# Attention laid out with the newest key tile's scores over the oldest's, query chunks copied by ScalarE inside the loop, down-weight sums at every fifth step, and two weight loads at other ring steps

## The chip, the cores and the metric

One Trainium2 chip, eight cores, each running the same program on its own half of a sequence; four cores make a die. The metric is device time in microseconds of the slowest core. In the text PE is TensorE's matmul, PEld its weight load, DVE VectorE, ACT ScalarE, POOL GpSimd and SP SyncE.

## The reference, cut to what matters

```
x = x + attention(layernorm(x))     # 4 sequences of 4096 tokens, 2048 features, 16 query heads, 4 key/value heads of 128
x = x + ffn(layernorm(x))           # 5632 inner features, ternary weights, silu(gate) * up

attention: scores = q k^T / sqrt(128)
           mask   = (key <= query) & ((key < 4) | (key >= query - 255))     # a window of 256 keys and 4 sink keys
           attn   = softmax over the masked keys;  out = attn v, then the output projection wo
```

A query tile of 128 tokens meets three key tiles of 128 (called oldest, middle, newest below) and the four sink keys. In the oldest tile only keys above the diagonal are in the window, in the newest only those on or below it: of each column pair of these two tiles exactly one is valid.

## The kernel before, in words

Each core works on 2048 tokens, in stages: layer norm with keys and values; 64 query chunks (one head, 512 tokens); attention; output projection and second layer norm; then twice (a span of 1024 tokens each) the gate and up products and the down product, whose 2x2 block products are formed from sums of blocks (seven products in place of eight).

**The attention loop.** `NSTEP` steps, written out in full for each engine by hand, in the same order of steps on all of them; nothing but semaphores holds the engines together. Step `n` holds the head pair `p = n`; two pairs make one iteration `it` (one query tile, one key/value head, four query heads), 128 pairs and 64 iterations in all. Each engine works strictly in its own order. In step `n`:

- PE: `scores(n)` (two products of 392 columns, 3 x 128 keys and 2 x 4 sink columns; line 547 with a mask product on line 545 for the first three query tiles, else line 550, and on even steps a mask product of 264 columns, line 556), on even steps `values` of an earlier iteration (three products of 512 columns, line 580, and the sinks' with 4 rows of weights, line 582), `prob_transposes(n-2)` (eight products of 128 columns, line 569), and then a filler: a whole query chunk or half of one (`q_half`, line 509, eight products of 512 columns), or half an output-projection block (`o_half`, line 525).
- DVE: `q_evacuate` of a finished chunk (line 784), on odd pairs two mask additions in PSUM (line 801), `maxima(n)` (line 804), `normalise(n-1)` (lines 810, 812, 817: clamp, reciprocal, and a diagonal matrix for each head), and at fixed steps parts of `d_sum` (lines 748 to 756), which sums the down weights for later.
- ACT: on even steps `ao_copy` (line 1143), then `pt_copy(n-2)` (line 1130) and two `exponentials(n)` (line 1136, each followed by a read of the accumulated sum).

`q_at(n)` gives PE's query filler and `q_done(n)` the chunk that is copied out: before, a whole chunk a step in steps 0 to 15 (chunks 8 to 23), then a half a step in steps 16 to 95 (24 to 63). All these chunks share PSUM bank 7, so the first half of a chunk waits (line 505) for the copy of the one before. Steps 96 to 101 have no filler; output halves fill steps 102 to 129, and there each block waits for `o_add` (DVE, line 825) of the one before.

`d_step(u)` gives the step of unit `u` (20 units in the loop, four sums each, two in each of the next two steps): every fourth step for the first fourteen, every sixth afterwards. POOL's queue is one list in fixed order: the raw down weights `d_load(u)`, which wait until unit `u-2` has been stored, stand between the query weights `wq_load(head)`; near the end `d_load(13)` stands directly ahead of `wq_load(13)`, which itself waits until chunk 47 is done (its buffer is head 11's). Head 13's first chunk is chunk 49.

**The down stage.** In each span 154 ring steps of eight products (line 694) each take 256 KB from a ring of ten buffers, which SP loads (`ring_load`, line 1343) from sums in memory; a load waits until its buffer is free. POOL stores results with adding (`store`, line 414) and, in the first span, loads the second span's first three weight tiles (`w_load(1, 0..2)`, 1 MB each, line 1468) once 11, 50 and 61 ring steps of the second half are done. Each such tile is summed by DVE (`w_sums`, lines 901 to 906) ahead of its use; one tile's products take 56 matmuls of 512 columns.

Of the kernel before, what the change touches and what calls it, by code (L numbers as in the profile page):

```python
# [12 lines left out]
F16 = mybir.dt.float16  # L13
AF = mybir.ActivationFunctionType
# [17 lines left out]
NMASK = 4  # L32
# [8 lines left out]
MK_N = 3 * SC_N + 2 * KT  # L41
# [7 lines left out]
def _make_mask(core):  # L49
    h = core % 2  # L50
    base = h * TOK
    qg = base + (128 * np.arange(NQI))[:, None, None] + \
        np.arange(128)[None, :, None]
    kb = 128 * np.arange(NQI)[:, None, None] + np.arange(384)[None, None, :]
    if h == 1:
        kg = np.where(kb < HALO, 1792 + kb, base + (kb - HALO))
        valid = np.ones(np.broadcast_shapes(qg.shape, kb.shape), dtype=bool)
    else:
        kg = np.where(kb < HALO, 0, base + (kb - HALO))
        valid = np.broadcast_to(kb >= HALO,  # L60
                                np.broadcast_shapes(qg.shape, kb.shape))
    ok = valid & (kg <= qg) & ((kg < SINK) | (kg >= qg - 255))
    m = np.full((NQI, 128, 388), NEG, dtype=np.float32)
    m[:, :, :384] = np.where(ok, 0.0, NEG)
    for qi in range(NQI):
        for j in range(SINK):
            if h == 0 and (128 * qi) <= (HALO + j) < (128 * qi + 384):
                continue
            qcol = base + 128 * qi + np.arange(128)
            m[qi, :, 384 + j] = np.where(j <= qcol, 0.0, NEG)  # L70

    w = np.full((NMASK, 128, SC_N), NEG, dtype=np.float32)
    for s, col in enumerate((0, KT, 2 * KT)):
        w[:, :, col:col + 128] = m[:NMASK, :, 128 * s:128 * s + 128]
    w[:, :, 128:KT] = m[:NMASK, :, 384:388]
    return np.ascontiguousarray(np.concatenate(
        [w[0], w[1], w[2], w[3, :, 0:KT], w[3, :, SC_N - KT:SC_N]], axis=1))
# [28 lines left out]
def build_nc():  # L106
# [5 lines left out]
    dmask = nc.dram_tensor("mask", [128, MK_N], F32, kind="ExternalInput").ap()  # L112
    dwqt = nc.dram_tensor("wqt", [16, 128, DC, 128], F32, kind="ExternalInput").ap()
# [55 lines left out]
    exb = [sb(f"ex_{i}", 12352 + 1568 * i, [128, 2, 392], F16) for i in range(2)]  # L169
    dgb = [sb(f"dg_{i}", 15488 + 512 * i, [128, 2, 128], F16) for i in range(2)]  # L170
    ptb = [sb(f"pt_{i}", 19584 + 4096 * i, [128, 4, 4, 128], F16) for i in range(2)]
# [88 lines left out]
    t_q, v_q = sem("t_q"), sem("v_q")  # L260
    t_s, v_m, a_exp = sem("t_s"), sem("v_m"), sem("a_exp")
    v_add = sem("v_add")
# [63 lines left out]
    NSTEP = NPR + 3  # L326

    def q_at(n):

        if n < 16:  # L330
            return 8 + n, (0, 1)
        if n < 96:
            return 24 + (n - 16) // 2, (n % 2,)
        return None

    def q_done(n):

        if 1 <= n <= 16:
            return 7 + n
        if 16 < n <= 96 and n % 2 == 0:  # L340
            return 24 + (n - 18) // 2
        return None

    O_FIRST, O_IN = 102, 14
# [17 lines left out]
    st_den = [stats[:, 8 + 2 * i:10 + 2 * i] for i in range(2)]  # L362
# [6 lines left out]
    def d_step(u):  # L369
        return 8 + 4 * u if u < 7 else 12 + 4 * u if u < 14 else 68 + 6 * (u - 14)  # L370
# [71 lines left out]
    def _(pe):  # L442
# [56 lines left out]
        def q_half(n, half):  # L499
            head, g = q_head(n)  # L500
            s = wq_slot(head)
            if half == 0:
                pe.wait_ge(m_wq[s], 16 * wq_uses(head))
                if n >= 8:
                    pe.wait_ge(v_q, n)
                elif n >= 2:
                    pe.wait_ge(v_q, n - 1)
# [22 lines left out]
        def scores(p):  # L530
            it, hp = divmod(p, 2)
            kv, qi = divmod(it, NQI)
            if p == 0:
                pe.wait_ge(a_v, NBT)
                pe.wait_ge(a_k, 20)
                pe.wait_ge(m_mask, 32)
            for e in range(2):
                n, head = 2 * p + e, 4 * kv + 2 * hp + e
                s = ph(2 * (p % 2) + e)
                pe.wait_ge(v_q, q_index(head, qi // 4) + 1)  # L540
# [3 lines left out]
                if qi < NMASK - 1:  # L544
                    pe.matmul(s[:, 0:SC_N], lhsT=idb, rhs=mkb[:, SC_N * qi:SC_N * qi + SC_N],
                              start=True, stop=False, skip_group_check=True)
                    k = pe.matmul(s[:, 0:SC_N], lhsT=q, rhs=keys[:, 0:SC_N],  # L547
                                  start=False, stop=True, skip_group_check=True)
                else:
                    k = pe.matmul(s[:, 0:SC_N], lhsT=q, rhs=keys[:, 0:SC_N],  # L550
                                  start=True, stop=hp == 1, skip_group_check=True)
                if qi >= NMASK - 1 and hp == 0:


                    cut = bass.AP(s.tensor, s.offset, [[1024, 128], [SC_N - KT, 2], [1, KT]])
                    k = pe.matmul(cut, lhsT=idb, rhs=mkb[:, 3 * SC_N:MK_N].rearrange(
                        "p (b k) -> p b k", b=2), start=False, stop=True, skip_group_check=True)
            k.then_inc(t_s, 1)

        def prob_transposes(p):  # L560

            pe.wait_ge(v_pr, 2 * (p + 1))
            if p >= 1:
                pe.wait_ge(a_pt, p)

            for s, col in enumerate((0, KT, 2 * KT, 128)):
                for e in range(2):
                    c = 256 * s + 128 * e
                    k = pe.matmul(pbt[2][:, c:c + 128], lhsT=exb[p % 2][:, e, col:col + 128],  # L569
# [3 lines left out]

        def values(it):
            kv, qi = divmod(it, NQI)
            pe.wait_ge(a_pt, 2 * (it + 1))
            if it >= 1:
                pe.wait_ge(a_ao, it)
            for s in range(3):
                pe.matmul(ph(6), lhsT=vt[:, kv, qi + s, :], rhs=ptb[it % 2][:, s, :, :],  # L580
                          start=(s == 0), stop=False)
            pe.matmul(ph(6), lhsT=vs[0:4, kv, :], rhs=ptb[it % 2][0:4, 3, :, :],  # L582
                      start=False, stop=True).then_inc(t_pv, 1)
# [4 lines left out]
        for n in range(NSTEP):  # L588
            if n < NPR:
                scores(n)  # L590
            if n >= 4 and n % 2 == 0:
                values((n - 4) // 2)
# [138 lines left out]
    def _(dve):  # L731
# [56 lines left out]
        def masked(p):  # L788

            return sum(1 for k in range(p + 1) if (k // 2) % NQI >= NMASK - 1 and k % 2 == 1)  # L790

        def maxima(p):
            qi, hp = (p // 2) % NQI, p % 2
            dve.wait_ge(t_s, p + 1)
            if qi >= NMASK - 1 and hp == 1:
                for e in range(2):


                    s = pbt[p % 2]
# [765 lines left out]
```

## Time and profile before

| | |
|---|---|
| runs, median (lowest to highest of 3) | 2499.14 us (2483.08 to 2503.61) |
| the profiled execution, its time | 2482.64 us |
| its span on the slowest core (core 3), fastest core | 2480.7 us, 2473.8 us |
| busy: PE, DVE, ACT, POOL | 2403.9, 1328.4, 779.8, 165.0 us |
| attention loop, first score to the last values' copy | 221.58 to 671.80 us |
| first span's gate/up, its down stage, second span's | 857 to 1391, 1391 to 1673, from 1673 us |

The span is the time from the first to the last instruction; the execution's time has 1.9 us more around it. A line number is that of the kernel before. A matmul of 512 columns shows a duration of 379 ns, but one starts every 0.213 us, since they are pipelined: 0.166 us of each is latency behind the next one's start.

### The profile page before, as it was taken

To read this page: it belongs to the slowest core of one execution; us is meant where nothing else is said; L and a number is where in the kernel's file an instruction comes from. 1 tells how busy PE (TensorE), PEld (TensorE's weight loads), DVE (VectorE), ACT (ScalarE), POOL (GpSimd) and SP (SyncE) were. 2 spreads that over 40 slices of the span, in tenths; PEclk is the share of its full clock that TensorE was granted. 3 is DMA by queue.
4 is the path that set the end of the run, shared out by engine and by line. 5 is a ranking of instruction groups with operands and counts; after the bars stand their busy time and mean duration, and the time that the engine had idled before them with its cause. 6 is when DMAs were issued, how large, how long until landed. Compare 5 with 4: busy or idle time off the path is not lost.

```text
span 2480.7 us, 35935 instructions; the slowest of 8 cores (2473.8 to 2480.7 us)
## 1 busy us (share of the span) xinstructions
PE 2403.9 (97%) x12264; PEld 1130.0 (46%) x12264; DVE 1328.4 (54%) x2462; ACT 779.8 (31%) x1407; POOL 165.0 (7%) x240
## 2 busy tenths in 40 slices
PE   4999999999999999999999999999999999999998
PEld 2544455454444444444444444434444444444443
DVE  4432577777633566666665612136656566671212
ACT  2332577778632333232323100003232323310000
POOL 0000000000000000100000001011000000000101
PEclk8999999999999999999999999999999999999999
DMA  9420455776345598888884469885555444446885
GB/s 219 131 67 1 97 127 112 143 149 151 121 152 185 156 173 175 163 171 160 168 167 87 128 170 202 214 196 87 90 90 91 86 85 86 85 124 170 191 232 107
DMA packets 148664, 341.55 MB, mean 138 GB/s; under 512 B 17924, under 2 KB 57348, under 8 KB 142084
## 3 DMA queue, kind: packets, MB, share of 16 engines
q0 software_dynamic: 46048, 155.64, 38.8%
q1 hardware_dynamic: 100328, 179.42, 23.1%
q10 hardware_dynamic: 2112, 4.19, 0.5%
q8 instruction: 105, 1.72, 0.3%
q14 instruction: 71, 0.58, 0.1%
HBM read 396.26 MB, written 78.12 MB: 191 GB/s over the span
## 4 chain that ended last, share of the span: by engine, by line
PE 91%; DMA 3%; DVE 2%; issue 2%; ACT 1%; DVEq 0%; POOLq 0%; POOL 0%; ACTq 0%; SPq 0%
PE pb L620 43%; PE pb L694 20%; PE pb L509 8%; PE pb L525 8%; PE pb L481 3%; PE pb L569 2%; DMA dring<-dnsums 2%; PE pb L468 2%; PE pb L580 1%; PE pb L550 1%; PE pb L706 1%; PE pb L582 1%; ACT xg L1084 1%; DMA wvt_sb<-wvt 1%; DVE xnst L775 1%
## 5 line engine op out<-in xcount | busy, mean ns | idle before, releaser
L620 PE MATMUL pb<-xh,wraw 128*128 128x512 f16 x2816 | 636.7, 379 | 0.0
L620 PE MATMUL pb<-xh,wsum 128*128 128x512 f16 x2112 | 484.9, 379 | 2.2 <-DVE x1t L825 1.2
L620 PEld LDWEIGHTS pb<-xh,wraw 128*128 128x128 f16 x2816 | 275.5, 98 | 332.0
L620 PEld LDWEIGHTS pb<-xh,wsum 128*128 128x128 f16 x2112 | 206.5, 98 | 251.9 <-issue 3.1
L694 PE MATMUL pb<-dring,h 128*128 128x512 f16 x1408 | 305.8, 379 | 4.0 <-DVE h L951 4.0
L509 PE MATMUL pb<-xg,wqb 128*128 128x512 f16 x1024 | 236.8, 379 | 6.2 <-DVE qao L784 4.8
L525 PE MATMUL pb<-wot,qao 128*128 128x512 f16 x1024 | 227.7, 379 | 0.8 <-ACT qao L1143 0.8
L694 PE MATMUL pb<-dring,hs 128*128 128x512 f16 x968 | 214.7, 383 | 10.6 <-DMA dring<-dnsums 10.5
L694 PEld LDWEIGHTS pb<-dring,h 128*128 128x128 f16 x1408 | 137.5, 98 | 170.7 <-issue 4.9
L1209 ACT COPY ev<-pb 128x512 f32<-128x512 f32 x88 | 51.6, 586 | 407.2 <-PE pb L620 394.5
L925 DVE TENSOR_TENSOR ev<-ev,ev 128x512 f32<-128x512 f32 x88 | 60.9, 692 | 207.6 <-ACT ev L1221 207.6
L1136 ACT ACTIVATE ex<-pb,stats 128x392 f16<-128x392 f32 x256 | 148.6, 588 | 31.3 <-DVE stats L804 31.0
L694 PEld LDWEIGHTS pb<-dring,hs 128*128 128x128 f16 x968 | 95.0, 99 | 128.5 <-issue 17.9
L525 PEld LDWEIGHTS pb<-wot,qao 128*128 128x128 f16 x1024 | 98.4, 98 | 112.2 <-issue 1.1
L509 PEld LDWEIGHTS pb<-xg,wqb 128*128 128x128 f16 x1024 | 95.4, 98 | 108.3 <-issue 10.0
L1130 ACT CAST pt<-pb 128x1024 f16<-128x1024 f32 x128 | 129.7, 1013 | 44.4 <-PE pb L569 44.4
L804 DVE TENSOR_REDUCE stats<-pb 128x2 f32<-128x784 f32 x128 | 123.9, 968 | 15.3 <-PE pb L547 9.9
L1239 ACT COPY dnp<-pb 128x512 f32<-128x512 f32 x16 | 8.2, 599 | 313.4 <-PE pb L694 313.4
L825 DVE TENSOR_TENSOR x1t<-pb,x1t 128x512 f32<-128x512 f32 x64 | 43.9, 689 | 99.5 <-PE pb L525 99.5
L940 DVE TENSOR_TENSOR ev<-ev,pb 128x512 f32<-128x512 f32 x88 | 60.5, 688 | 56.5 <-PE pb L620 56.2
L947 DVE TENSOR_TENSOR ev<-ev,pb 128x512 f32<-128x512 f32 x88 | 60.5, 688 | 49.1 <-PE pb L620 44.3
L784 DVE TENSOR_SCALAR qao<-pb 128x512 f16<-128x512 f32 x64 | 44.0, 687 | 78.0 <-PE pb L509 78.0
(119 smaller groups left out, 2366.9 us busy)
## 6 DMA issues: line engine op xcount, KB each, us to landing
dring<-dnsums SPq DMA_DIRECT2D x297, 256.0 KB, 4.5
wraw<-gt POOLq DMA_DIRECT2D x44, 1024.0 KB, 9.1
wraw<-ut POOLq DMA_DIRECT2D x44, 1024.0 KB, 9.1
draw<-dnt POOLq DMA_DIRECT2D x44, 512.0 KB, 9.8
dnsums<-dsum SPq DMA_DIRECT2D x44, 512.0 KB, 7.2
dnsums<-draw SPq DMA_DIRECT2D x44, 384.0 KB, 6.1
xb<-xo SPq DMA_DIRECT2D x16, 1024.0 KB, 7.0
x1t<-xo SPq DMA_DIRECT2D x16, 1024.0 KB, 6.9
```

Of the source, the lines that this page charges most:

```text
L481: k = pe.matmul(ph(4 + hc % 2)[:, 0:ng], lhsT=wkt_sb[:, hc, dc, :], rhs=x[:, dc, :], start=(dc == 0), stop=(dc == DC - 1))
L509: k = pe.matmul(ph(q_bank(n)), lhsT=wqb[s][:, dc, :], rhs=xg[g][:, dc, :], start=(dc == 0), stop=(dc == DC - 1))
L525: i = pe.matmul(ph(o_bank(m)), lhsT=qao[:, t, hh, :], rhs=wot_sb[k][:, hh, :], start=(hh == 0), stop=(hh == NH - 1))
L620: i = pe.matmul(ph(bank), lhsT=w[:, c, :], rhs=x[:, :, c, :], start=(first and c == 0), stop=(c == 7), skip_group_check=True)
L694: i = pe.matmul(ph(banks[tp]), lhsT=h[:, c, 128 * tp:128 * tp + 128], rhs=dring[ring_slot(r)][:, k, :], start=(first and c == 0), stop=(c ...
L804: dve.reduce_max(st_neg[p % 2], pbt[p % 2].rearrange("p (e k) -> p e k", e=2)[:, :, 0:SC_N], AX.X, negate=True).then_inc(v_m, 1)
L925: dve.tensor_add(y67, p1, y67).then_inc(v_sum5, 1)
L940: dve.tensor_add(y6, y6, ph(Z)).then_inc(v_sum5, 1)
L947: dve.tensor_add(p1, p1, ph(Y)).then_inc(v_sum5, 1)
L1130: act.copy(ptb[it % 2][:, :, 2 * hp:2 * hp + 2, :], pbt[2].rearrange("p (s e q) -> p s e q", s=4, e=2)).then_inc(a_pt, 1)
L1136: act.activation(exb[p % 2][:, e, 0:SC_N], ph(2 * (p % 2) + e)[:, 0:SC_N], AF.Exp, bias=st_neg[p % 2][:, e:e + 1], accum_out=st_sum[p % 2] ...
L1209: act.copy(ev_y6[m], ph(Y)).then_inc(a_sn, 1)
```

## The change

1. **Scores.** The mask products on line 556 and DVE's mask additions go. `overlay(p)` copies the newest tile's scores over the oldest's where the key is on or below the diagonal (a predicated copy in PSUM, 2 x 128 columns), so maxima and exponentials run over 260 columns in place of 392.
2. **Transposes.** Four products in place of eight. ACT writes middle and overlaid tile; `triangles(it)` (DVE, one instruction with 1024 results) splits the overlaid tile into oldest and newest by two 0/1 masks.
3. **Sinks.** The four heads' sink probabilities are collected in one tile, transposed by one 128-column product an iteration, copied by ACT, and multiplied by four products of 128 columns with 128 rows of weights, zero but for the sinks.
4. **Normalising.** No clamp of its own; both diagonals in one instruction, the sink columns in another.
5. **Order.** `values` move to odd steps and one step later, with `ao_copy`; query chunks: a whole one a step for steps 0 to 11, halves in 12 to 99, copied by ACT (ahead of `pt_copy`, but behind `ao_copy`); output halves from step 104.
6. **Down sums** at `8 + 5u`.
7. **Weight loads** of the second span's second and third tile after 70 and 77 ring steps, both ahead of the last four stores.

```diff
-        if n < 16:
+        if n < 12:
             return 8 + n, (0, 1)
-        if n < 96:
-            return 24 + (n - 16) // 2, (n % 2,)
+        if n < 100:
+            return 20 + (n - 12) // 2, (n % 2,)
...
-    O_FIRST, O_IN = 102, 14
+    O_FIRST, O_IN = 104, 14
...
     def d_step(u):
-        return 8 + 4 * u if u < 7 else 12 + 4 * u if u < 14 else 68 + 6 * (u - 14)
+        return 8 + 5 * u
...
-            for s, col in enumerate((0, KT, 2 * KT, 128)):
+            for s, col in enumerate((KT, 0)):
...
+            pe.matmul(ph(6)[:, 0:128], lhsT=exs[it % 2].rearrange("p h s -> p (h s)"), rhs=idh,
+                      start=True, stop=True).then_inc(t_sk, 1)
...
+            for h in range(4):
+                pe.matmul(ph(6)[:, 128 * h:128 * h + 128], lhsT=vz[:, kv, h, :], rhs=pts[it % 2],
+                          start=False, stop=False, skip_group_check=True)
...
+            if n >= 4 and n % 2 == 0 and (n - 4) // 2 < NIT:
+                sink_transpose((n - 4) // 2)
...
+            dve.copy_predicated(
+                out=s[:, :, 0:128],
+                mask=tri[:, 0, :].bitcast(U16).unsqueeze(1).to_broadcast([128, 2, 128]),
+                data=s[:, :, 2 * KT:2 * KT + 128]).then_inc(v_cp, 1)
...
+            dve.scalar_tensor_tensor(dgb[i], rec.to_broadcast([128, 2, 128]), 1e9,
+                                     idh.unsqueeze(1).to_broadcast([128, 2, 128]),
+                                     ALU.min, ALU.mult).then_inc(v_pr, 1)
...
+            dve.tensor_mul(b[:, 1:3], b[:, 3, :, :].unsqueeze(1).to_broadcast([128, 2, 4, 128]),
+                           tri[:, 1:3, :].unsqueeze(2).to_broadcast([128, 2, 4, 128])
+                           ).then_inc(v_pm, 1)
...
             if n < NPR:
+                overlay(n)
+            if 1 <= n <= NPR:
+                reciprocals(n - 1)
+            if n < NPR:
                 maxima(n)
             if 1 <= n <= NPR:
                 normalise(n - 1)
+            if n >= 3 and n % 2 == 1 and (n - 3) // 2 < NIT:
+                triangles((n - 3) // 2)
...
+            act.activation(qao[:, 4 * g:4 * g + 4, head, :],
+                           ph(q_bank(n)).rearrange("p (t q) -> p t q", t=4),
+                           AF.Copy, scale=QSCALE).then_inc(a_q, 1)
...
-            if n >= 4 and n % 2 == 0 and (n - 4) // 2 < NIT:
-                ao_copy((n - 4) // 2)
+            if n >= 5 and n % 2 == 1 and (n - 5) // 2 < NIT:
+                ao_copy((n - 5) // 2)
+            if q_done(n) is not None:
+                q_evacuate(q_done(n))
             if 0 <= n - 2 < NPR:
                 pt_copy(n - 2)
+            if n >= 4 and n % 2 == 0 and (n - 4) // 2 < NIT:
+                sink_copy((n - 4) // 2)
...
-                    pool.wait_ge(t_dg, 77 + (11, 50, 61)[(e - 16) // 4])
-                    w_load(1, (e - 16) // 4)
+                    pool.wait_ge(t_dg, 77 + 11)
+                    w_load(1, 0)
+                if sp == 0 and e == 28:
+
+                    pool.wait_ge(t_dg, 77 + 70)
+                    w_load(1, 1)
+                    pool.wait_ge(t_dg, 154)
+                    w_load(1, 2)
```

## Rows read from the trace of the kernel before

**Rows 1.** The page's chain that ended last, by engine
```profile
PE 91%; DMA 3%; DVE 2%; issue 2%; ACT 1%; DVEq 0%; POOLq 0%; POOL 0%; ACTq 0%; SPq 0%
```

**Rows 2.** Busy time by stretch: loop steps 0-15, 16-95, 96-101, 102 on
```profile
221.58:300.82 79.24, 77.63 (x447) 38.33 (x446) 42.11 (x110) 37.88 (x85) 3.17 (x6) 1.00 0.31 64
300.82:562.72 261.90, 257.29 (x1694) 135.18 (x1693) 200.45 (x573) 197.55 (x436) 18.07 (x32) 1.00 0.67 133
562.72:577.06 14.34, 11.30 (x85) 5.50 (x84) 11.00 (x36) 13.07 (x31) 1.43 (x2) 1.00 0.97 248
577.06:671.80 94.74, 90.45 (x587) 45.71 (x587) 72.51 (x199) 75.66 (x157) 2.22 (x6) 1.00 0.37 100
```
Columns: stretch, its length, busy us (instructions) of PE, PEld, DVE, ACT and POOL, granted clock, DMA share, GB/s.

**Rows 3.** The timeline (start us, us, engine, line) of steps 42 and 43
```profile
385.63 0.33 PE L550 MATMUL pb<-kf,qao 128*128 128x392 f16 x1
...
386.93 0.38 PE L582 MATMUL pb<-pt,vs 4*128 4x512 f16 x1
387.10 0.68 DVE L784 TENSOR_SCALAR qao<-pb 128x512 f16<-128x512 f32 x1
387.24 0.62 PE L569 MATMUL pb<-dg,ex 128*128 128x128 f16 x8
...
387.93 1.89 PE L509 MATMUL pb<-xg,wqb 128*128 128x512 f16 x8
...
389.66 0.49 PE L550 MATMUL pb<-kf,qao 128*128 128x392 f16 x2
...
389.99 0.61 PE L569 MATMUL pb<-dg,ex 128*128 128x128 f16 x8
...
390.69 1.01 ACT L1130 CAST pt<-pb 128x1024 f16<-128x1024 f32 x1 [0.34 <-PE pb L569]
```

**Rows 4.** Groups by line and shape, VectorE (busy us, mean ns of one, idle before)
```profile
L801 DVE TENSOR_TENSOR pb<-pb,mk 128x264 f32<-128x264 f32 x104 | 40.4, 435 | 26.8 <-PE pb L550 26.7
L804 DVE TENSOR_REDUCE stats<-pb 128x2 f32<-128x784 f32 x128 | 123.9, 968 | 15.3 <-PE pb L547 9.9
L812 DVE RECIPROCAL stats<-stats 128x2 f32<-128x2 f32 x128 | 21.2, 166 | 13.9 <-DVE stats L810 0.9
L901 DVE TENSOR_TENSOR wsum<-wraw 128x1024 f16<-128x1024 f16 x88 | 60.3, 685 | 0.6 <-DMA wraw<-gt 0.6
L937 DVE SCALAR_TENSOR_TENSOR h<-ev,us_sb,ev 128x512 f16<-128x512 f32 x44 | 32.6, 742 | 0.0
L756 DVE TENSOR_TENSOR dsum<-draw,dsum 128x512 f16<-128x512 f16 x44 | 18.7, 425 | 4.6
L825 DVE TENSOR_TENSOR x1t<-pb,x1t 128x512 f32<-128x512 f32 x64 | 43.9, 689 | 99.5 <-PE pb L525 99.5
```

**Rows 5.** Groups by line and shape, ScalarE
```profile
L1136 ACT ACTIVATE ex<-pb,stats 128x392 f16<-128x392 f32 x256 | 148.6, 588 | 31.3 <-DVE stats L804 31.0
L1130 ACT CAST pt<-pb 128x1024 f16<-128x1024 f32 x128 | 129.7, 1013 | 44.4 <-PE pb L569 44.4
L1143 ACT CAST qao<-pb 128x512 f16<-128x512 f32 x64 | 37.5, 586 | 48.2 <-PE pb L582 47.9
...
L1136 ACT ACT_TABLE_LOAD x1 | 1.3, 1283 | 28.8 <-DVE stats L804 28.8
```

**Rows 6.** The chain that ended last, in order of time, around head 13's weights
```profile
442.32 10.28 DMA dnsums<-dsum
...
459.14 8.89 DMA wqb<-wqt
```

**Rows 7.** Waits of PE, 1640 to 1680 us (total, times, longest)
```profile
PE pb L694 <- DMA dring<-dnsums: 6.0, 3, 3.7
```

**Rows 8.** The timeline of POOL and PE, 1636 to 1675 us
```profile
1636.69 0.73 POOL L1468 DMA_DIRECT2D wraw<-gt  x1 [3.68 <-PE pb L694]
...
1658.03 15.13 PE L694 MATMUL pb<-dring,hs 128*128 128x512 f16 x56 [3.65 <-DMA dring<-dnsums]
```

**Rows 9.** Busy time by stretch, end of the first down stage (columns as rows 2)
```profile
1660.00:1670.00 10.00, 10.00 (x39) 4.11 (x38) 0.00 (x0) 0.00 (x0) 0.00 (x0) 0.80 0.70 178
```

More of the change, by code:

```diff
@@ L31 @@
 NQI = 16
-NMASK = 4
+NMASK = 3
 NIT = NKV * NQI
@@ L50, in _make_mask, with _make_tri @@
     h = core % 2
[L51 to L77, printed above, removed]
+    w = np.zeros((NMASK, 128, SC_N), dtype=np.float32)
+    w[:, :, SC_N - KT:SC_N - KT + SINK] = 0.0
+    if h == 0:
+        i = np.arange(128)[:, None]
+        for qi in range(NMASK):
+            for s, col in enumerate((0, KT, 2 * KT)):
+                if qi + s < 2:
+                    w[qi, :, col:col + 128] = NEG
+            w[qi, :, 128:KT] = np.where(np.arange(SINK)[None, :] <= 128 * qi + i - 256, 0.0, NEG)
+    return np.ascontiguousarray(np.concatenate(list(w), axis=1))
+def _make_tri():
+    r, c = np.arange(128)[:, None], np.arange(128)[None, :]
+    return np.ascontiguousarray(np.stack([c <= r, r > c, r <= c], axis=1).astype(np.float32))
 def _prep_lhsT(w, oc):
@@ L572, in prob_transposes, with sink_transpose @@
             k.then_inc(t_pt, 1)
+        def sink_transpose(it):
+            pe.wait_ge(v_sx, 2 * (it + 1))
+            if it >= 1:
+                pe.wait_ge(a_ao, it)
+            pe.matmul(ph(6)[:, 0:128], lhsT=exs[it % 2].rearrange("p h s -> p (h s)"), rhs=idh,
+                      start=True, stop=True).then_inc(t_sk, 1)
         def values(it):
             kv, qi = divmod(it, NQI)
+            if it == 0:
+                pe.wait_ge(a_vz, 4)
+            pe.wait_ge(a_sk, it + 1)
             pe.wait_ge(a_pt, 2 * (it + 1))
[L577 to L583, printed above, removed]
+            pe.matmul(ph(6), lhsT=vt[:, kv, qi + 1, :], rhs=ptb[it % 2][:, 0, :, :],
+                      start=True, stop=False, skip_group_check=True)
+            for h in range(4):
+                pe.matmul(ph(6)[:, 128 * h:128 * h + 128], lhsT=vz[:, kv, h, :], rhs=pts[it % 2],
+                          start=False, stop=False, skip_group_check=True)
+            pe.wait_ge(v_pm, it + 1)
+            pe.matmul(ph(6), lhsT=vt[:, kv, qi, :], rhs=ptb[it % 2][:, 1, :, :],
+                      start=False, stop=False, skip_group_check=True)
+            pe.matmul(ph(6), lhsT=vt[:, kv, qi + 2, :], rhs=ptb[it % 2][:, 2, :, :],
+                      start=False, stop=True, skip_group_check=True).then_inc(t_pv, 1)
         for n in range(8):
@@ L590, in _ @@
                 scores(n)
-            if n >= 4 and n % 2 == 0:
-                values((n - 4) // 2)
+            if n >= 5 and n % 2 == 1:
+                values((n - 5) // 2)
             if 0 <= n - 2 < NPR:
                 prob_transposes(n - 2)
+            if n >= 4 and n % 2 == 0 and (n - 4) // 2 < NIT:
+                sink_transpose((n - 4) // 2)
             if q_at(n):
@@ L850, in _ @@
         dve.tensor_scalar_mul(us_sb, us_sb, HSCALE).then_inc(v_us, 1)
-        dve.wait_ge(m_mask, 32)
-        for n in range(7):
+        dve.wait_ge(m_mask, 48)
+        for n in range(0, 8, 2):
             q_evacuate(n)
         for n in range(NSTEP + 1):
-            if n == 0:
-                q_evacuate(7)
-            if q_done(n) is not None:
-                q_evacuate(q_done(n))
             if o_done(n) is not None:
@@ L1123, in _, with q_evacuate, sink_values @@
                 k_copies((i - 3) // 4)
+        def q_evacuate(n):
+            head, g = q_head(n)
+            act.wait_ge(t_q, n + 1)
+            act.activation(qao[:, 4 * g:4 * g + 4, head, :],
+                           ph(q_bank(n)).rearrange("p (t q) -> p t q", t=4),
+                           AF.Copy, scale=QSCALE).then_inc(a_q, 1)
+        def sink_values():
+            act.wait_ge(p_vz, 1)
+            for h in range(4):
+                act.copy(vz[32 * h:32 * h + SINK, :, h, :], vs[0:SINK]).then_inc(a_vz, 1)
         def pt_copy(p):
@@ L1415, in _ @@
         pool.dma_start(out=mkb, in_=dmask).then_inc(m_mask, 16)
+        pool.dma_start(out=tri, in_=dtri).then_inc(m_mask, 16)
+        pool.memset(vz, 0.0).then_inc(p_vz, 1)
+        pool.memset(exs[0], 0.0).then_inc(p_vz, 1)
+        pool.memset(exs[1], 0.0).then_inc(p_vz, 1)
         wq_load(4)
```

122 lines of the change are left out of this document (69 added, 53 removed).

## The prediction

> **What bounds the kernel now.** I read first the chain that ended last: 91% of it lies on PE [rows 1], so PE's work and its pauses are the time. Then the attention loop in four stretches, split where the filler changes [rows 2]: 16 steps with a whole query chunk (79.2 us), 80 with half a chunk (261.9), 6 with nothing (14.3), and the rest with output halves (94.7), 450.2 in all. DVE and ACT are busy some three quarters of the second stretch, so neither is the bound there, but both sit in the loop that feeds PE.
>
> The timeline of one iteration shows how a step is made up [rows 3]. The even step lasts from 385.63 to 389.66, 4.03 us; the odd one is 0.33 of scores (389.66 to 389.99), then eight transposes (8 x 0.057, from 387.24 to about 387.70) and eight filler products of 0.213, 1.72. Columns at 2.4 GHz explain 3.53 us of the even step: 784 scores, 528 mask, 2048 values, 1024 transposes, 4096 filler. The rest is in two places. The sinks' product starts at 386.93 and runs 0.213, yet the transposes start only at 387.24: 0.1 us lost behind it, and as much ahead of it. And the filler starts at 387.93 though the transposes were through by 387.70: it waits for DVE's chunk copy, 387.10 + 0.68 = 387.78, and starts 0.15 later. From these rows come three delays that I use below: 0.166 us from a matmul's last start to its end (379 - 213 ns), 0.09 from there to ACT (389.99 + 0.61 = 390.60, copy at 390.69), 0.15 from a copy's end to PE.
>
> The second place to look is the first down stage: PE waits 6.0 us for the ring near its end [rows 7], right after the 1 MB weight load of 1636.69, and the last 56 products then take 15.1 us [rows 8], where 56 x 0.213 + 0.17 = 12.1: the granted clock there is 0.80 in the mean [rows 9], between the levels of 1.2 and 2.4 GHz. That corner costs 6.0 + 3.0 = 9.0 us.
>
> **The change, part by part: columns.** An iteration has 1568 + 528 + 2048 + 2048 = 6192 columns before and 1568 + 1024 + 128 + 2048 = 4768 after (twelve iterations carry 1568 of mask either way, and lose 896). Together 52 x 1424 + 12 x 896 = 84,800, or 35.3 us. The four-row product's 0.2 us, 64 times, goes as well: 12.8 us, as all sinks' weights now have 128 rows. That is what PE could gain; what matters is what it then waits for.
>
> **Half-chunk steps (12 to 99).** PE's odd step is 0.33 scores, 0.87 values (3 x 0.213 + 4 x 0.057), 0.23 transposes, 1.73 filler: 3.16 us, no wait in it. The even step has only 0.33 + 0.23 + 0.06 = 0.62 ahead of its filler, since the values have left it. The chunk copy cannot keep up with that: 0.166 + 0.09, 0.586 on ACT (512 columns, as line 1143's [rows 5]), 0.15 back: 1.0 us after the step's start. So PE pauses some 0.4 us in each even step. ACT comes to the copy no sooner: in the odd step `ao_copy` starts at 0.33 + 0.87 + 0.26 = 1.46, `pt_copy` 0.55 later (both queued), the exponentials at 2.5; one takes 588 ns with 392 columns, about 480 with 260 (132 columns at the 0.834 ns that lines 1130 and 1143 give: 1013 - 586 over 512), and the pair blocks ACT for 0.92, until 3.42, while the chunk ends at 3.16 + 0.26 = 3.42. A tie: any further delay on ACT goes straight to PE. The copy's price lies between 0 (if it found cover) and 0.6; I take 0.41. Period: 3.16 + 0.62 + 0.41 + 1.73 = 5.92, against 261.9 / 40 = 6.55. 44 iterations: 260.5, and 2.0 for six masked odd steps of 0.33: 262.5.
>
> DVE must fit into 5.92. Per step: overlay 0.43 (no predicated copy in the trace; nearest is line 801, 264 columns in PSUM in 435 ns; from the other side twice that, 0.87), maxima over 520 columns 968 - 264 x 1.025 = 0.70 (slope from lines 801 and 804), reciprocal 0.17, the diagonals 742 - 256 x 1.025 = 0.48 (line 937; at most 0.74), sinks 0.22 (742 - 504 x 1.025); per iteration triangles 0.685 (line 901, same count of f16 results; 1.21 if it ran at line 801's rate) and down sums 2/5 of 4 x 0.42 = 0.67 [rows 4]. Sum 2 x 2.00 + 1.36 = 5.36: hidden, with 0.56 to spare. At all upper ends it is 7.28.
>
> **Whole-chunk steps (0 to 11).** A chunk is copied in every step, 3.46 us of filler behind it. Without values 1.0 + 3.46 = 4.45. But in odd steps from 5 on the copy stands behind `ao_copy`: 1.46 + 0.55 + 0.59 + 0.15 = 2.75, and the step lasts 6.2 (6.5 in step 5 with its masks). Eight at 4.45, one at 6.5, three at 6.2: 60.7 us for 12 chunks. Four chunks fewer than before are done here.
>
> **Steps without filler.** Four in place of six. The loop from exponentials over reciprocal and maxima to the next exponentials is 1.03 + 0.1 + 0.17 + 0.70 + 0.1 = 2.1, I take 2.2 each: 8.8 for 14.3.
>
> **Output steps.** The even step again lacks the values' cover: `o_add` is 0.26 + 0.69 + 0.15 = 1.1 after the step's start, so 1.1 + 1.73 + 3.16 = 6.0; DVE has 5.36 - 0.67 + 2 x 0.69 (add and statistics) = 6.07, rows that overlap a little. 14 x 6.1 = 86 for 94.7.
>
> **Head 13's weights.** Before, the sums of unit 11 landed at 442.32 + 10.28 = 452.6, well ahead of chunk 47's end, which released `wq_load(13)`: 459.14 + 8.89 = 468.03 [rows 6]; PE waited about 1 us. With one unit in five steps unit 11 is summed in steps 64 and 65, two steps before chunk 47 ends instead of five. Counting from that end: sums done at -4.8, stored 7 to 10 us later, so `d_load(13)`, ahead in POOL's list, goes out at +3 to +6, and the query weights behind it land 9 to 11 later, at +12 to +17, while chunk 49's products want them at 5.9 + 1.0 = +6.9. A wait of 5 to 10; I take 8, with bounds 3 and 14 (clock loss as in rows 9 included). The other units get more room, not less.
>
> Loop: 60.7 + 262.5 + 8 + 8.8 + 86 = 426.0, for 450.2: 24.2 us less.
>
> **Weight loads.** After 70 ring steps every ring load has been issued (they run ten ahead of 77), so the ring's waits near the end go: -9.0. The load of tile 1 goes out 7 x 1.71 = 12 us before the stage's end and takes some 9 to 15; DVE has eight results of 0.69 us to finish before its sums, some 6 us after the end, and tile 2's come one tile of products (56 x 0.213 = 12 us) after the stage's end, for a load issued at that end. Hidden; without that cover some 5 us a tile. The load after 11 steps stays.
>
> **Sum.** 24.2 + 9.0 = 33.2; 2482.6 - 33.2 = 2449.4 for an execution like the profiled one. The median of the runs lies 16.5 us (0.7%) above that execution; after runs can sit at either level, so I put the time between: 2456.
>
> **One rule weighed.** The chunk copy becomes an activation. Line 1136's first one shows a table load of 1.28 us [rows 5], and there is no second one in the loop, though the second layer norm's Identity runs between exponentials. The Trainium skill (ScalarE: Activation LUTs, on table sets) says that the tables hold one set at a time and that cheap functions such as copy and identity are filler in every set; by that, the sum stays. A copy outside the set would be rival D.
>
> **The rivals.** A: the copies find cover after all (ACT earlier than the tie): 44 x 0.41 and some 2 us of the early steps less, 2429. For it: ties resolve either way; against: 0.62 us of cover is short of 1.0. B, the slower side: DVE becomes the bound, at the overlay in PSUM. It begins to bind at 5.92 us per iteration, eats the whole gain at about 6.5 (33 us over 58 iterations), and at 7.28 costs 44 x 1.36 + 14 x 1.9 = 86: 2535. For it: predicated copy and broadcast operands have no row; against: each has a neighbour that fits. C: transfers take the gain back: head 13 at 14 in place of 8, its clock loss 3 more, and the moved loads make PE wait at the second span's start for what the ring saved, 9: 2467. For it: POOL's fixed order; against: some 6 us of slack at the sums. D: the copy switches tables, 2 x 1.28 for 56 chunks: 144 us, 2593. That the change does not do what it says I count with C.
>
> **Chances.** Forecast 0.64 (own range 2436 to 2462), A 0.12, B 0.07, C 0.15, D 0.02. About 1% is what a measurement can tell from no change: 2457.8 on the profiled execution's level. Faster by more: 0.12 and most of the forecast's, 0.59: 0.71. Within: 0.05 and C: 0.20. Slower: B, D: 0.09. The range 2428 to 2490 holds forecast, A and C, at the profiled execution's level or the median's.
>
> **What would show it.** Right: even half-chunk steps of 2.7 to 2.8 us with a PE wait of 0.3 to 0.5 for line `q_evacuate` on ACT, odd ones of 3.1 to 3.2; odd steps 5 to 11 above 6; a wait for wqb of several us at step 70; no wait for the ring near the first down stage's end; no PE wait in the second span's first tiles. Wrong: DVE with no idle time in the loop (B), an overlay above 0.6 us, table loads in the loop (D), a loop outside 415 to 440 us.

## The result and the profile after

The changed kernel takes 0.9918 of the time of the kernel before (95% interval 0.9895 to 0.994): 0.8% less, some 20 us of 2501.88. The forecast was 33 us on one level (2482.6 to 2449.4) and 43 against the median, 1.3 to 1.7%. The sign was right; the gain was less than two thirds of what was forecast, and just under the 1% that the prediction took as the bound of a clear change.

In some executions of either kernel two or four cores run the stage ahead of the loop at a lower clock and reach the loop some 20 us late, core 5 of the profile below among them (at 241.18 us), so everything below counts from the loop's start.

PE carries the chain as before, a little less of it [rows 1]:

```profile
PE 89%; ACT 3%; DVE 3%; DMA 3%; issue 2%; DVEq 0%; SPq 0%; POOL 0%; ACTq 0%; POOLq 0%
```

The loop by stretch answers to [rows 2]: steps 0 to 11, 12 to 99, 100 to 103, and 104 on. First the slowest core, core 5 (columns as there):

```profile
241.18:301.69 60.51, 55.08 (x301) 26.80 (x300) 23.56 (x66) 28.35 (x79) 2.11 (x4) 1.00 0.30 51
301.69:571.26 269.57, 254.43 (x1618) 134.90 (x1616) 194.11 (x552) 189.07 (x571) 17.86 (x32) 0.99 0.64 129
571.26:579.08 7.82, 5.67 (x46) 3.18 (x44) 7.17 (x22) 6.13 (x20) 2.69 (x4) 1.00 0.54 123
579.08:685.04 105.96, 79.09 (x486) 40.44 (x485) 68.85 (x177) 56.25 (x161) 2.22 (x6) 0.90 0.50 130
```

and the fastest, core 2, second and fourth stretch alone:

```profile
280.90:542.76 261.86, 253.08 (x1618) 134.52 (x1617) 194.06 (x552) 188.75 (x571) 18.59 (x34) 1.00 0.62 135
...
551.49:651.17 99.68, 79.29 (x486) 40.48 (x485) 68.33 (x176) 55.60 (x159) 2.22 (x6) 0.92 0.48 130
```

| us | before, core 3 | forecast | after, core 5 | after, core 2 |
|---|---|---|---|---|
| steps 0 to 11 | | 60.7 | 60.5 | 60.5 |
| steps 12 to 99, wait for head 13 with them | | 270.5 | 269.6 | 261.9 |
| steps 100 to 103 | | 8.8 | 7.8 | 8.7 |
| steps 104 on | | 86 | 106.0 | 99.7 |
| loop | 450.2 | 426.0 | 443.9 | 430.8 |
| behind the loop | 1808.9 | 1799.9 | 1795.5 | 1795.4 |

On core 5 four of the five terms came out within 0.2 to 4.4 us. A single one is 20 us off: the output steps, where PE is busy for only 79.1 of the 106.0 us. Core 2 seems to have nearly the whole forecast gain (19.4 in the loop, 13.5 behind it), but by chance: it is set here against core 3 of the kernel before, the slowest, and one term's surplus hides another's loss. Against core 2 of the kernel before (448.0 and 1806.3 us) it gains 17.2 and 10.9.

The timeline of steps 47 and 48 on core 5 (PE and the copy alone; [rows 3] had the kernel before):

```profile
405.36 0.49 PE L548 MATMUL pb<-kf,qao 128*128 128x392 f16 x2
...
406.79 1.89 PE L510 MATMUL pb<-xg,wqb 128*128 128x512 f16 x8
...
408.51 0.49 PE L548 MATMUL pb<-kf,qao 128*128 128x392 f16 x2
...
408.77 0.60 ACT L1152 ACTIVATE qao<-pb 128x512 f16<-128x512 f32 x1
...
409.51 1.89 PE L510 MATMUL pb<-xg,wqb 128*128 128x512 f16 x8 [0.23 <-ACT qao L1152]
...
411.24 0.49 PE L548 MATMUL pb<-kf,qao 128*128 128x392 f16 x2
```

The odd step is 408.51 - 405.36 = 3.15 us, the even one 2.73. The copy starts 0.26 after the even step's start, and the filler 1.00 after it. The groups of VectorE in the loop, by line and shape [rows 4]:

```profile
L808 DVE TENSOR_REDUCE stats<-pb 128x2 f32<-128x520 f32 x128 | 89.6, 700 | 4.8 <-DVE pb L800 0.4
L800 DVE COPY_PREDICATED pb<-tri,pb 128x256 f32<-128x256 uint16 x128 | 54.5, 426 | 91.6 <-PE pb L548 89.9
L822 DVE SCALAR_TENSOR_TENSOR dg<-stats,idh 128x256 f16<-128x256 f32 x128 | 53.1, 415 | 0.2 <-DVE stats L813 0.2
L837 DVE TENSOR_TENSOR pt<-pt,tri 128x1024 f16<-128x1024 f16 x64 | 44.3, 692 | 25.4 <-ACT pt L1166 24.5
L829 DVE SCALAR_TENSOR_TENSOR exs<-stats,ex 128x8 f16<-128x8 f32 x128 | 20.4, 159 | 0.0
```

and of ScalarE [rows 5]:

```profile
L1176 ACT ACTIVATE ex<-pb,stats 128x260 f16<-128x260 f32 x256 | 121.4, 484 | 59.0 <-DVE stats L808 58.9
...
L1152 ACT ACTIVATE qao<-pb 128x512 f16<-128x512 f32 x57 | 34.1, 599 | 18.1 <-PE pb L510 17.9
...
L1176 ACT ACT_TABLE_LOAD x1 | 1.3, 1283 | 1.4 <-DVE stats L808 1.4
```

The waits of PE in core 5's loop (total, times, longest) name what is left; head 13's is the answer to [rows 6]:

```profile
PE pb L526 <- DVE x1t L847: 25.4, 13, 20.2
PE pb L510 <- ACT qao L1152: 13.4, 44, 1.1
PE pb L510 <- DMA wqb<-wqt: 7.1, 1, 7.1
```

The first line holds the 20 us: one wait of 20.2 in step 106 (24.4 us long on this core, 17.9 to 24.4 on all eight). VectorE can't add the first residual tile, since the tile isn't there. Where it was, in the timeline:

```profile
574.34 0.56 POOL L1454 DMA_DIRECT2D draw<-dnt  x1 [15.01 <-DMA dnsums<-dsum]
...
574.89 2.15 POOL L1502 DMA_DIRECT2D wot<-wot  x3
...
575.17 0.49 SPq L1323 DMA_DIRECT2D dnsums<-dsum  x1
...
575.75 1.27 SPq L1332 DMA_DIRECT2D x1t<-xo  x2
...
606.39 0.69 DVE L847 TENSOR_TENSOR x1t<-pb,x1t 128x512 f32<-128x512 f32 x1 [19.14 <-DMA x1t<-xo]
...
607.23 3.57 PE L526 MATMUL pb<-wot,qao 128*128 128x512 f16 x8 [20.24 <-DVE x1t L847]
```

SP sends the tile's load (line 1332) only behind unit 18's store (line 1323), which goes out 0.6 us earlier; and from 0.9 us before it POOL sends three output-weight loads of 1 MB. These three stand in POOL's list behind unit 19's raw load (line 1454), which had itself waited 15.01 us for a store. The DMA issues of this stretch (number, KB each, median us to landing), after:

```profile
wot<-wot POOLq DMA_DIRECT2D x3, 1024.0 KB, 21.2
x1t<-xo SPq DMA_DIRECT2D x2, 1024.0 KB, 31.4
```

and in the kernel before, from 560 us:

```profile
x1t<-xo SPq DMA_DIRECT2D x2, 1024.0 KB, 12.3
wot<-wot POOLq DMA_DIRECT2D x2, 1024.0 KB, 21.4
```

The rows for x1t are medians of two loads, of which the first is the tile in question. Shortest, median and longest of the two, after and before:

```profile
DMA to landing us min/median/max: 30.5/31.4/32.4
DMA to landing us min/median/max: 8.9/12.3/15.7
```

In the kernel before the first load went out at 562.96 and its tile was first used at 585.2: 22.2 us of room for a landing of 8.9. Now VectorE is ready for it at 606.39 - 19.14 = 587.25: 11.5 us of room for a landing of 30.5. So 10.7 us of room went and 21.6 of landing came, and 13.3 had been to spare: 19.0, VectorE's wait. Over the cores this load lands in 6.0 to 9.2 us before and 24.2 to 30.5 after.

The first down stage's end ([rows 7 to 9]) on core 5, POOL and PE:

```profile
1661.27 0.74 POOL L1520 DMA_DIRECT2D wraw<-ut  x1 [0.29 <-issue]
1673.36 0.74 POOL L1520 DMA_DIRECT2D wraw<-gt  x1 [11.35 <-PE pb L702]
...
1653.61 19.16 PE L702 MATMUL pb<-dring,hs 128*128 128x512 f16 x88
1672.60 1.89 PE L628 MATMUL pb<-xh,wsum 128*128 128x512 f16 x8
```

No wait stands on these rows: 88 products take 88 x 0.213 + 0.17 = 18.9 at the full clock, 19.16 measured, and the second span's first products follow at once.

### The profile page after: what moved, and what is told of

Same layout as the page of the kernel before. It is cut to its first block, busy times and chain, and to the rows that moved or that the text cites. A ratio compares the mean times of both kernels' runs of the same rounds, so it can differ in the third digit from the quotient of the medians.

```text
span 2480.5 us, 35641 instructions; the slowest of 8 cores (2446.6 to 2480.5 us)
## 1 busy us (share of the span) xinstructions
PE 2385.7 (96%) x11904; PEld 1119.2 (45%) x11904; DVE 1294.1 (52%) x2362; ACT 739.3 (30%) x1535; POOL 167.7 (7%) x244
## 4 chain that ended last, share of the span: by engine, by line
PE 89%; ACT 3%; DVE 3%; DMA 3%; issue 2%; DVEq 0%; SPq 0%; POOL 0%; ACTq 0%; POOLq 0%
PE pb L628 43%; PE pb L702 21%; PE pb L526 9%; PE pb L510 6%; PE pb L469 3%; PE pb L482 3%; DMA x1t<-xo 1%; DVE stats L808 1%; ACT ex L1176 1%; ACT qao L1152 1%; ACT pt L1166 1%; PE pb L548 1%; PE pb L714 1%; PE pb L454 1%; DMA wvt_sb<-wvt 0%
## 5 line engine op out<-in xcount | busy, mean ns | idle before, releaser
L510 PE MATMUL pb<-xg,wqb 128*128 128x512 f16 x1024 | 242.1, 384 | 20.6 <-ACT qao L1152 13.4
L1257 ACT COPY ev<-pb 128x512 f32<-128x512 f32 x88 | 51.6, 586 | 392.6 <-PE pb L628 354.6
L1176 ACT ACTIVATE ex<-pb,stats 128x260 f16<-128x260 f32 x256 | 121.4, 484 | 59.0 <-DVE stats L808 58.9
L800 DVE COPY_PREDICATED pb<-tri,pb 128x256 f32<-128x256 uint16 x128 | 54.5, 426 | 91.6 <-PE pb L548 89.9
L808 DVE TENSOR_REDUCE stats<-pb 128x2 f32<-128x520 f32 x128 | 89.6, 700 | 4.8 <-DVE pb L800 0.4
L964 DVE TENSOR_TENSOR ev<-ev,pb 128x512 f32<-128x512 f32 x88 | 60.5, 687 | 56.4 <-PE pb L628 56.4
L1269 ACT COPY ev<-pb 128x512 f32<-128x512 f32 x88 | 51.6, 587 | 100.9 <-PE pb L628 100.9
```

Of the source, the lines that this page charges most:

```text
L510: k = pe.matmul(ph(q_bank(n)), lhsT=wqb[s][:, dc, :], rhs=xg[g][:, dc, :], start=(dc == 0), stop=(dc == DC - 1))
L800: dve.copy_predicated(out=s[:, :, 0:128], mask=tri[:, 0, :].bitcast(U16).unsqueeze(1).to_broadcast([128, 2, 128]), data=s[:, :, 2 * KT:2 * ...
L808: dve.reduce_max(st_neg[p % 2], s[:, :, 0:SX], AX.X, negate=True).then_inc(v_m, 1)
L964: dve.tensor_add(y6, y6, ph(Z)).then_inc(v_sum5, 1)
L1176: act.activation(exb[p % 2][:, e, :], ph(2 * (p % 2) + e)[:, 0:SX], AF.Exp, bias=st_neg[p % 2][:, e:e + 1], accum_out=st_sum[p % 2][:, e:e ...
```

## The experiments

The theory after reading this: the prices and the steps' shapes hold, and two transfers at fixed places in a queue eat part of the gain, the first residual tile (14 to 20 us) and head 13's weights (1 to 8). The rivals: the new copy by ScalarE or the down sums' spacing costs it, or the moved weight loads.

A loop is counted below as in the table, to the last values' copy (e9's expectation counts 1.0 us less). A mean loop is that of the eight cores in the profiled execution: 448.8 us in the kernel before, 437.4 in the changed one.

**The residual tile's load ahead of unit 18's store (e1).** The chunk that has to be through first is then the 62nd, not the 64th.

```diff
-        for u in range(19):
+        for u in range(18):
             d_store(u)
...
-        sp_.wait_ge(t_q, 64)
+        sp_.wait_ge(t_q, 62)
         x1_in(0)
+        d_store(18)
+        sp_.wait_ge(t_q, 64)
         x1_in(1)
```

> The changed kernel with one order changed on SP: the load of the first residual tile (x1_in(0)) is issued when chunk 61 is done, ahead of the store of unit 18, so some 17 us earlier and ahead of POOL's last three output-weight loads. Theory (the missing gain is PE's wait for that tile, 14 to 20 us at the first output block's add): the wait falls below 3 us, step 106 from 24 to about 3 us, every core's span by 14 to 20 us, undisturbed cores to 2428 to 2445, the ratio to the kernel before to 0.983 to 0.986. Rival 1 (the loss is the lower clock of some cores in the first stage, which no edit here touches): the wait goes but the ratio stays near 0.992. Rival 2 (the DMA engines are simply full then, whatever the order): the wait only shrinks by some 4 us or moves to the second tile's add.

Measured: 0.9887 (0.9813 to 0.9961). The gain is smaller than expected, and the interval still holds the changed kernel's 0.9918; the effect shows in the waits and the loop. The mean loop is 423.9 us, 13.5 less, and on core 5 432.1 for 443.9. PE's wait for the tile is at most 1.4 us. On five cores step 106 falls to 3.5 us; on cores 3, 5 and 7 it still has 10.3 to 11.7, as the next transfer is late there: PE's timeline in step 106 on core 5.

```profile
572.56 0.58 PE L561 MATMUL pb<-dg,ex 128*128 128x128 f16 x4 [5.82 <-DVE dg L822]
574.61 3.51 PE L526 MATMUL pb<-wot,qao 128*128 128x512 f16 x8 [1.35 <-DVE x1t L847]
```

VectorE stands still for 7.2 us ahead of a down sum that waits for unit 19's raw load, with the diagonals behind it; and after that pause eight products take 3.51 in place of 1.89 us.

**Head 13's weights ahead of unit 13's raw load (e2).**

```diff
-        d_load(13)
         wq_load(13)
+        d_load(13)
```

> The changed kernel with wq_load(13) ahead of d_load(13) in POOL's list. Theory (the wait of 8 us at step 70 comes from that order): the load goes out when chunk 47 ends, lands 9 us later for a use at 6.9, so step 70 falls from 10.95 to some 5 us or less, and the loop is 6 us shorter; the wait at step 106 stays. Rival (the load is late because the DMA engines are full): step 70 stays above 9 us.

Measured: 0.9897 (0.9797 to 0.9998). Step 70 falls from 10.95 to 6.0 us on the slowest core, and from 7.6 to 4.8 in the mean of the cores; PE still waits 2.9 for these weights there, since the load's buffer comes free only with chunk 47. Step 106 stays at 23.1. The mean loop is 435.2 us, 2.2 less, where 6 had been expected.

**The down sums at their old steps (e3).**

```diff
-        return 8 + 5 * u
+        return 8 + 4 * u if u < 7 else 12 + 4 * u if u < 14 else 68 + 6 * (u - 14)
```

> The changed kernel with the down sums at the steps of the kernel before (every fourth, then every sixth). Theory (the even spacing makes both waits late in the loop, as it pushes units 11 and 17 to 19 to later steps): step 70 at 4 to 6 us in place of 10.95, the wait at step 106 below 3 us in place of 20, perhaps 2 us of new waits of DVE for a store near step 62; ratio 0.980 to 0.985. Rival (the waits come from the faster loop alone, spacing has no part): step 106 keeps 10 us or more of wait.

Measured: 0.996 (0.9916 to 1.0005), a miss: I had expected a gain over the changed kernel. The tile's wait does go (PE waits at most 0.9 us for it), yet the waits of the slowest core show others in its place, PE's:

```profile
PE pb L561 <- DVE dg L822: 25.7, 7, 8.2
```

and, behind them, VectorE's:

```profile
DVE dsum L756 <- DMA draw<-dnt: 31.9, 5, 9.6
```

At every fourth step a unit has 4 x 2.94 = 11.8 us where it had 13.1 before, and its raw load no longer lands in time: steps 23, 31, 55 and 63 take 9 to 13 us on this core. The mean loop is 447.9 us, hardly less than the 448.8 of the kernel before. So the even spacing, which I had booked as harmless, is what lets the shorter loop pay at all; its price is the later units at the end.

**The weight loads at their old places (e4), and the new places alone in the kernel before (e5).**

```diff
-                if sp == 0 and e == 16:
-                    pool.wait_ge(t_dg, 77 + 11)
-                    w_load(1, 0)
-                if sp == 0 and e == 28:
-                    pool.wait_ge(t_dg, 77 + 70)
-                    w_load(1, 1)
-                    pool.wait_ge(t_dg, 154)
-                    w_load(1, 2)
+                if sp == 0 and e in (16, 20, 24):
+                    pool.wait_ge(t_dg, 77 + (11, 50, 61)[(e - 16) // 4])
+                    w_load(1, (e - 16) // 4)
```

> The changed kernel with the two weight loads back at ring steps 50 and 61. Theory (they made PE wait for the ring near the end of the first down stage, and the slower clock after it): ring waits of 5 to 10 us per core come back there, the stage is 6 to 10 us longer, ratio 0.995 to 0.997. Rival (the move only shifted the wait to the second span's first tiles): stage longer but the second span's start shorter by as much, ratio unchanged at 0.992.

> The kernel before with nothing but the new places of the two weight loads. Theory (the move alone buys what the prediction gave it): TensorE's waits for the ring at the end of the first down stage go (before 3 to 6 us on one core, five such waits on all), the loop is as before (449 us, no step touched), and the time falls by 5 to 12 us: a ratio of 0.995 to 0.998. Rival (the later loads are only awaited at the start of the second span): ring waits gone, but 5 to 9 us of TensorE waiting for w there, ratio 0.999 to 1.002.

Measured: e4 0.9961 (0.9916 to 1.0006), e5 0.9959 (0.9913 to 1.0005). The waits of PE between 1560 and 1760 us, in e4 on core 2:

```profile
PE pb L702 <- DMA dring<-dnsums: 6.1, 5, 2.3
```

and in e5 on its slowest core (one other core has 2.0 us, six have none):

```profile
PE pb L694 <- DMA dring<-dnsums: 1.8, 1, 1.8
```

The kernel before has 3.9 to 10.3 us there by core. Behind the loop the median core takes 1806.4 us in the kernel before, 1795.5 in the changed one, 1805.4 in e4 and 1798.4 in e5, whose mean loop is that of the kernel before (448.9). The theory fits both, and the rival (PE waits for the moved weights) has nothing in either trace; each interval alone just touches 1.

**Both repairs (e6).** The diffs of e1 and e2 together.

> The changed kernel with both repairs, the first residual tile's load ahead of the store of unit 18 and head 13's weights ahead of unit 13's raw load. Theory (the two waits are separate and add up): step 70 falls from 10.95 to 6 us or less, step 106 from 24.4 to at most 12 (what remains there is VectorE's wait for unit 19's raw load), the loop on a core with the earlier clock is 422 to 427 us, and the ratio to the kernel before 0.982 to 0.987. Rival (what one transfer gains the next one loses, the queue being full): the loop stays at 431 us or above, with a new wait of 5 us or more at another step, and the ratio is 0.987 to 0.990 as with either repair alone.

Measured: 2447.27 us, 0.9808 (0.9727 to 0.9888). The two add up: the mean loop is 419.2 us, 18.2 less than the changed kernel's, where e1 had taken off 13.5 and e2 2.2. The slowest core's loop is 427.4 us, the forecast 426.0; cores 1 and 2, which have next to no wait for a transfer, take 414.9 and 415.2, of which some 84.4 from step 104 on, where I had forecast 86. What the slowest core still waits for:

```profile
PE pb L510 <- ACT qao L1152: 13.5, 44, 1.1
PE pb L561 <- DVE dg L822: 7.7, 2, 6.3
PE pb L526 <- DVE x1t L847: 6.5, 13, 1.4
PE pb L510 <- DMA wqb<-wqt: 2.6, 1, 2.6
```

**Late issue or slow landing? (e8)** The order of the changed kernel kept, the last two weight loads held on POOL.

```diff
+                if (g, i) == (3, 0):
+                    pool.wait_ge(m_x2[0], 16)
```

> The changed kernel with its order of loads kept, but the last two output-weight loads (2 MB) held on GpSimd until the first residual tile has landed. It tells apart why that tile took 31.4 us to land where it took 12 to 16 before. Theory A (the weight loads beside it make it slow): it lands in 12 to 18 us, step 106 takes 6 to 12 us instead of 24.4, a ratio of 0.984 to 0.988 to the kernel before. Theory B (it is late because it is issued late, behind unit 18's store, and the landing is slow for another reason): it still lands in 25 us or more, step 106 takes 18 us or more, ratio 0.990 to 0.993. Half of each: 20 us to land, step 106 at 12 to 16. If the two held weights are then late themselves, TensorE waits at step 110 for them and the time is given back there.

Measured: 0.9856 (0.9777 to 0.9936). POOL's timeline on the slowest core:

```profile
554.79 0.71 POOL L1504 DMA_DIRECT2D wot<-wot  x1
570.68 1.43 POOL L1504 DMA_DIRECT2D wot<-wot  x2 [15.18 <-DMA x1t<-xo]
```

The tile, issued at 554.75, lands in 15.4 us in place of 30.5 (13.0 to 18.0 over the cores; the 31.4 of the expectation is the median of both tiles), with one weight load beside it in place of three. Step 106 falls to 9.4 us, and PE's wait for the tile from 13.9 to 20.2 us to 1.5 to 7.7 by core. So the crowding is shown, and it is the larger part; the late issue is the rest. Some of it is given back: PE waits 2.7 us for the held weights. The Trainium skill (DMA: Bandwidth & Descriptors, Queues, rings and completion order) says that each DMA engine takes turns between the queues that have work for it, a packet at a time; that agrees with a load from SP's queue that slows as POOL's queue fills, though no run here shows the packets' turns.

**The half chunks' ends on odd steps (e7).** Both repairs, and the first half of a chunk in odd steps, so that ACT copies (ahead of `ao_copy` now) while PE has the values; 13 whole chunks in place of 12.

```diff
-        if n < 12:
+        if n < 13:
             return 8 + n, (0, 1)
-        if n < 100:
-            return 20 + (n - 12) // 2, (n % 2,)
+        if n < 99:
+            return 21 + (n - 13) // 2, ((n - 13) % 2,)
...
```

> Both repairs, and the half chunks' ends moved onto the odd steps, so that ScalarE copies a chunk while TensorE has the values of the iteration ahead of it, with whole chunks in one step more. Theory (an even step of 2.72 us holds 0.4 us of TensorE waiting for the copy that just ended the step before): even steps take 2.3 to 2.45 us and odd ones 3.15, TensorE's 44 waits for the copy (13.4 us together) go, the loop shortens by 12 to 18 us against the kernel with the two repairs, ratio 0.976 to 0.982. Rival (the step is set by something else, ScalarE's or VectorE's chain of 5.4 us per two steps, or the scores' banks): even steps stay at 2.7 or odd ones grow by the same, no gain, ratio as with the two repairs, 0.983 to 0.989.

Measured: 2435.56 us, 0.9757 (0.9675 to 0.9838). Two steps of PE, from an odd one's start:

```profile
399.72 0.33 PE L548 MATMUL pb<-kf,qao 128*128 128x392 f16 x1
...
402.70 0.49 PE L548 MATMUL pb<-kf,qao 128*128 128x392 f16 x2
...
403.32 1.89 PE L510 MATMUL pb<-xg,wqb 128*128 128x512 f16 x8
405.04 0.49 PE L548 MATMUL pb<-kf,qao 128*128 128x392 f16 x2
```

The even step is 2.34 us: the filler starts 0.62 after the step does, as the forecast had it for a copy that finds cover, and PE's 44 waits for the copy are 7, of 1.4 us together. The mean loop is 407.5 us, 11.7 less than e6's, at the lower end of what was expected. On the slowest core it is 409.9, 427.4 in e6. Of these 17.5, steps 0 to 11 give 5.0 (55.5 for 60.5), steps 12 to 99 give 11.6 (35 even steps without masks alone 35 x 0.39 = 13.7, of which waits take some back), and the steps from 104 on 7.2, since this core doesn't meet the wait that e6's slowest has in step 106; steps 100 to 103 take 6.4 back, with a wait of 5.1 in step 101.

**Unit 19's raw load ahead of the held weights (e9), and output halves the other way round too (e10).**

```diff
+                if (g, i) == (3, 0):
+                    pool.wait_ge(m_draw[1], 160)
...
-    O_FIRST, O_IN = 104, 14
+    O_FIRST, O_IN = 103, 14
```

(Both stand on e7. e9 has the first part alone; in e10 the halves' parity in `o_at` and `o_done` follows.)

> Both repairs and the odd chunk ends, and the last two output-weight loads held until unit 19's raw load has landed. Theory (the three weight loads beside it keep that raw load from landing, as they did with the first residual tile): step 101, 7.74 us without this, falls to 3.2 to 4.5 us and the loop from 408.9 to 404 to 406 us; the held weights land some 10 us later and TensorE may wait 0 to 3 us for them at step 111. Ratio 0.972 to 0.979 to the kernel before. Rival (the raw load is late because it is issued late): step 101 stays at 7 us or more, and the held weights cost 3 us or more at step 111: no gain, 0.976 to 0.982.

> The same, with the output chunks' first halves moved onto the odd steps, behind the values, so that VectorE's addition of the chunk before (0.69 us) runs while TensorE has the values. Theory: TensorE's waits for that addition in the loop (6 us in 13 tiles, 0.4 to 0.5 each) go, an output iteration of 5.98 us takes 5.5 to 5.6, the loop shortens by 5 to 6 us against the kernel without this, ratio 0.970 to 0.977. Rival (the first residual tile is needed one step sooner, and the exponentials' chain paces these steps): a wait of 2 us or more at step 105, output iterations at 5.8 us or more, a gain under 2 us.

Measured: e9 has no interval; its loops are 399.5 to 409.4 us by core (mean 405.0), e7's 404.0 to 410.6 (407.5). Step 101 takes 4.8 to 6.3 us on four cores, where e7 has 6.1 to 7.8 on four, but step 111 now takes up to 9.7. On those four cores unit 19's raw load lands in 17.7 to 18.8 us, in e7 in 18.2 to 19.0: the theory that the held weights kept it from landing is not borne out. e10: 0.9753 (0.9696 to 0.9809), no different from e7 by the intervals. PE's twelve waits for the addition go, and an output iteration without other waits takes 5.5 us, as expected; yet the loops are 399.7 to 410.6 (403.7), in the mean only 1.3 less than e9's. On cores 2 and 4 PE waits 5.8 and 4.7 us for the tile, needed a step sooner, and on all eight 1.8 to 6.2 for output weights. So some wait for a transfer remains at the loop's end on every core.

## Why the prediction was wrong, point by point

- **The step that failed** is "Output steps ... 14 x 6.1 = 86", and with it "The other units get more room, not less" under head 13's weights. It is a missing term, not a mis-sized one: I counted the loads behind `d_load(13)` and never the residual tile's, which SP issues behind unit 18's store and chunk 64. Units 17 to 19 get later, not roomier, with `8 + 5u` (unit 18 at step 98, before at 92), chunks end at step 99 in place of 95, and the outputs begin two steps later, not four; all three are in the diff. The output steps took 13.7 us more than forecast on core 2 and 20.0 on core 5. With the load issued sooner (e1, e6) or the sums at their old steps (e3) PE waits at most 1.5 us for the tile on any core, and with two weight loads held (e8) at most 7.7. The forecast's own sign of being wrong, a loop outside 415 to 440 us, shows on cores 5 and 7 (443.9 and 443.3).
- **Half-chunk steps**: forecast 5.92 us an iteration, 3.16 and 2.76; measured 5.88, 3.15 and 2.73. Forecast 0.41 of pause for the copy; e7 gets 0.39 back. **Whole-chunk steps** 60.7, measured 60.5. **Steps without filler** 8.8, measured 7.8 to 8.7.
- **Head 13**: forecast 8 with bounds 3 and 14; step 70 is 3.3 to 10.95 us by core, 0.6 to 8.2 more than an even step's 2.73. The size was that of the worst core. e2 shows that more than half of it (2.8 of 4.9 us in the mean) is the order in POOL's list.
- **VectorE's prices**: overlay 0.43 forecast, 0.426 measured; maxima 0.70 and 0.700; triangles 0.685 and 0.692; diagonals 0.48 and 0.415; sinks 0.22 and 0.159. Rival B has no ground.
- **Table loads**: one of 1.28 us in the loop, as before, and none beside the 57 chunk copies that stand between exponentials. Rival D is out. The Trainium skill (ScalarE: Activation LUTs, on table sets) has copy as filler in every set, and this trace agrees.
- **Weight loads**: forecast 9.0, read on core 3; against that core cores 5 and 2 take 13.4 to 13.5 us less behind the loop. Core 3 was the worst there: core by core the gain is 7.6 to 13.6 us (10.8 in the median), and e4 loses 9.9 of it in the median. PE's waits for the ring on core 3 were 10.5 us in the whole stage, where I had read 6.0 in a window. The other 4.5 stand at 1555.8 and 1560.0, behind the load after 11 ring steps, which the change leaves in place; e5 still has such waits on three cores, so they are not shown to be a gain of the moved loads.
- **The rivals**: C is the nearest in kind and in time (transfers take gain back, 2467), but none of its three places is where it went: the second span waits for nothing, and head 13 cost at most 8.2, near the 8 of the forecast.

With the missing transfer alone put right (e1), the profiled execution takes 2452.14 us, where 2449.4 was forecast. e6 seems to fit as well (2447.27 us, and 427.4 of loop for 426.0), but that is in part luck: e6 has also lost most of the wait for head 13 that the forecast priced at 8 us, and on its slowest core other waits for transfers stand in its place.

## What to carry to other kernels

When a loop gets shorter, every transfer that is issued and needed inside it must be counted again in the new time: room from issue to first use, set against landing with what else is then in flight; here that list would have been worth more than the exact prices of the instructions. A fixed order in a queue ties loads to work that they don't depend on, and respacing that work moves them. A half-step's parity is worth trying wherever a copy has just ended a product and the next one needs its bank.

## What the runs showed of the hardware that I had not expected

- Waiting costs more than its length. While PE stood for the tile on core 5, and just after it (busy time by stretch, columns as rows 2):

```profile
590.00:606.30 16.30, 0.00 (x0) 0.00 (x0) 0.00 (x0) 0.00 (x0) 0.00 (x0) 0.52 1.03 231
606.30:612.00 5.70, 4.77 (x17) 1.98 (x18) 3.41 (x10) 1.03 (x4) 0.00 (x0) 0.58 0.68 253
```

  The granted clock is near its lower level (1.2 GHz is 0.50) once PE stands still, and the eight products behind the wait take 3.57 us in place of 1.89.
- The first of two loads of 1 MB from SP landed in 8.9 us (core 3, kernel before) when it went out 0.5 us ahead of two weight loads of POOL, in 15.4 (e8, core 2) beside one and a raw load, and in 30.5 (changed kernel, core 5) beside three and a raw load, at a DMA share of 1.03.
- Between 80 and 220 us core 5's PE is busy all the time at a granted clock of 0.81 in the mean, between the two levels, and core 2's, in the same execution with the same program, 134 us of 140 at 1.00; what decides between them is not settled here.
